# Expert tokens sorted and sent chunk by chunk instead of all at once

### Which function is being tuned?

```python
probs = softmax(xt @ router_w)                       # 1024 tokens, 8 experts
topw, topi = top_k(probs, 2)
g  = silu(einsum('td,edh->eth', xt, ew1)) * einsum('td,edh->eth', xt, ew3)
eo = einsum('eth,ehd->ted', g, ew2)                  # expert width 128
sel = take_along_axis(eo, topi[:, :, None], axis=1)
moe_out = sum(topw[:, :, None] * sel, axis=1)
sparse = rmsnorm(moe_out, moe_norm_w)

h = x + rmsnorm(attention(x) @ wo, attn_norm_w)      # dense path
dense = h + rmsnorm((silu(h @ w1) * (h @ w3)) @ w2, ff_norm_w)
out = x_residual + dense + sparse
```

### Which lines change?

The sorted list is split in two, one for items 0 to 3 and one for items 4 to 7, each with its own counts, places, owners and DRAM lists. A list has up to 15 blocks, so there are 30 blocks in eight groups. The first chunk is routed in slots 10 to 14 and sent in slots 14 to 17, its weights are loaded three blocks a slot in slots 15 to 19, and its expert blocks start in slot 18. The second chunk is routed in slots 16 and 17 and sent in slots 17 and 18; its weights go into the same 15 places, each group when the first chunk's group there is done. The sorted rows get a buffer of their own. The first chunk's results are fetched and added before the second's.

```diff
-    NS = 2 * B + NE - 1
+    NS = 2 * (B // NC) + NE - 1
...
+        xs = sb("xs", [P, NS, D])
...
-        xs = terms[:, :, :, :, :].rearrange("p f r n c -> p (f r n c)")[:, 0:NS * D].bitcast(F32)\
-            .rearrange("p (j d) -> p j d", d=D)
...
-        xs_dram = nc.dram_tensor("xs_dram", (NS * P, D), F32, kind="Internal").ap()
-        ys_dram = nc.dram_tensor("ys_dram", (NS * P, D), F32, kind="Internal").ap()
+        xs_dram = [nc.dram_tensor(f"xs_dram{c}", (NS * P, D), F32, kind="Internal").ap() for c in range(NC)]
+        ys_dram = [nc.dram_tensor(f"ys_dram{c}", (NS * P, D), F32, kind="Internal").ap() for c in range(NC)]
...
-        EARLY = {NI + GAP + 3: (0,), NI + GAP + 4: (1,), NI + GAP + 5: (2,), NI + GAP + 6: (3,), NI + GAP + 7: (4,)}
+        EARLY = {NI + GAP + 1: (0,), NI + GAP + 2: (1,), NI + GAP + 3: (2, 3), NI + GAP + 4: (4,), NI + GAP + 5: (5,),
+                 NI + GAP + 6: (6,), NI + GAP + 7: (7,)}
...
-        SENT = [(k, b) for b in range(B) for k in range(2)]
-        SEND_AT = {NI + GAP - 1: (0, 6), NI + GAP: (6, 16)}
+        SENT = [(k, t) for t in range(4) for k in range(2)]
+        SEND_AT = {14: ((0, 0, 2),), 15: ((0, 2, 4),), 16: ((0, 4, 7),), 17: ((0, 7, 8), (1, 0, 3)), 18: ((1, 3, 8),)}
+        OWN_AT = {15 + n: range(3 * n, 3 * n + 3) for n in range(5)}
+        SORTED_AT = {18: (0, 1), 19: (2, 3)}
+        CLEAR_AT = {4 + n: n for n in range(NC * NG)}
 
         def blocks_of(g):
-            return range(4 * g, min(4 * g + 4, NS))
+            return range(4 * (g % NG), min(4 * (g % NG) + 4, NS))
 
...
-            def expert_weights(g):
-                sp.wait_ge(owner_set, 1)
-                for j in blocks_of(g):
-                    row = sp.value_load(owner_i[0:1, j:j + 1], min_val=0, max_val=(NE - 1) * P)
+            def expert_weights(c, blocks):
+                sp.wait_ge(owner_set, c + 1)
+                for j in blocks:
+                    g = NG * c + j // 4
+                    if c and j % 4 == 0:
+                        sp.wait_ge(down_ready, g - NG + 1)
+                    row = sp.value_load(owner_i[0:1, c, j:j + 1], min_val=0, max_val=(NE - 1) * P)
                     sp.dma_start(ew[:, j, :], expert_w[bass.DynSlice(row, P), :]).then_inc(ew_in[g], 16)
 
             def sorted_in(g):
-                sp.wait_ge(xs_out, 16 * len(SENT))
-                sp.wait_ge(sk_ready, 2 * NI)
+                c = g // NG
+                sp.wait_ge(xs_out[c], 16 * len(SENT))
+                if c:
+                    sp.wait_ge(xe_full, g - NG + 1)
                 js = blocks_of(g)
                 sp.dma_start(xs[:, js[0]:js[-1] + 1, :],
-                             xs_dram.rearrange("(j p) d -> p j d", p=P)[:, js[0]:js[-1] + 1, :]).then_inc(xs_in[g], 16)
+                             xs_dram[c].rearrange("(j p) d -> p j d", p=P)[:, js[0]:js[-1] + 1, :]).then_inc(xs_in[g], 16)
 
             def sorted_out(g):
                 sp.wait_ge(ye_sb, g + 1)
                 js = blocks_of(g)
-                sp.dma_start(ys_dram.rearrange("(j p) d -> p j d", p=P)[:, js[0]:js[-1] + 1, :],
+                sp.dma_start(ys_dram[g // NG].rearrange("(j p) d -> p j d", p=P)[:, js[0]:js[-1] + 1, :],
                              y_sb[:, g % 2, 0:len(js) * D].rearrange("p (j d) -> p j d", d=D)).then_inc(ys_out[g % 2], 16)
 
...
+                if n in OWN_AT:
+                    expert_weights(0, OWN_AT[n])
                 at(sum_rows, item_at(n - 3))
-                if n == NI + GAP:
-                    expert_weights(0)
-            expert_weights(1)
-            expert_weights(2)
-            sorted_in(0)
-            sorted_in(1)
-            for g in range(2, NG):
-                if g > 2:
-                    expert_weights(g)
-                sorted_in(g)
+                for g in SORTED_AT.get(n, ()):
+                    sorted_in(g)
             for g in range(NG):
+                sorted_out(g)
+                expert_weights(1, blocks_of(g))
+                sorted_in(NG + g)
+            for g in range(NG, NC * NG):
                 sorted_out(g)
...
-            def send_rows(lo, hi):
+            def send_rows(c, lo, hi):
 
                 if lo == 0:
-                    pool.wait_ge(rows_set, 1)
-                    pool.wait_ge(xs_zero, 16)
-                    pool.wait_ge(ln2_ready, B)
-                for k, b in SENT[lo:hi]:
-                    n = B * k + b
-                    pool.indirect_dma_start(xs_dram[:, :], bass.IndirectOffsetOnAxis(ap=row_i[:, n:n + 1], axis=0),
-                                            xn2[:, b, :], None).then_inc(xs_out, 16)
-
-            def fetch_rows():
+                    pool.wait_ge(rows_set, c + 1)
+                    pool.wait_ge(xs_zero[c], 16 * NG)
+                    pool.wait_ge(ln2_ready, 4 * c + 4)
+                for k, t in SENT[lo:hi]:
+                    n = 4 * k + t
+                    pool.indirect_dma_start(xs_dram[c][:, :], bass.IndirectOffsetOnAxis(ap=row_i[:, c, n:n + 1], axis=0),
+                                            xn2[:, 4 * c + t, :], None).then_inc(xs_out[c], 16)
+
+            def fetch_rows(c):
 
                 for t in range(2):
-                    pool.wait_ge(ys_out[t], 16 * (NG // 2))
-                pool.wait_ge(pv_done, 2 * NI)
-                for b in range(B):
-                    for k in range(2):
-                        n = B * k + b
-                        pool.indirect_dma_start(yg[:, k, b, :], None, ys_dram[:, :],
-                                                bass.IndirectOffsetOnAxis(ap=row_i[:, n:n + 1], axis=0))\
-                            .then_inc(yg_in[b], 16)
+                    pool.wait_ge(ys_out[t], 16 * (NG // 2) * (c + 1))
+                if c == 0:
+                    pool.wait_ge(pv_done, 2 * NI)
+                for k, t in SENT:
+                    n = 4 * k + t
+                    pool.indirect_dma_start(yg[:, k, 4 * c + t, :], None, ys_dram[c][:, :],
+                                            bass.IndirectOffsetOnAxis(ap=row_i[:, c, n:n + 1], axis=0))\
+                        .then_inc(yg_in[4 * c + t], 16)
 
...
-                if n in SEND_AT:
-                    send_rows(*SEND_AT[n])
-            fetch_rows()
+                for part in SEND_AT.get(n, ()):
+                    send_rows(*part)
+            fetch_rows(0)
+            fetch_rows(1)
             for c in range(NC):
-                for t in range(0, 4, 2):
-                    pool.wait_ge(ss_m, 4 * c + t + 2)
-                    rms(2, slice(4 * c + t, 4 * c + t + 2)).then_inc(rr_m, 1)
+                pool.wait_ge(ss_m, 4 * c + 4)
+                rms(2, slice(4 * c, 4 * c + 4)).then_inc(rr_m, 1)
 
...
-                if E0 + 2 <= J < E0 + NG + 2:
-                    take_y(J - 2 - E0)
+                if 2 <= J < NC * NG + 2:
+                    take_y(J - 2)
                 if J == L0 + 3:
                     dense_squares(0)
+                    moe_squares(0)
 
...
-                if n == B:
-                    clear_sorted()
-                if n == NI + GAP - 1:
-                    route_exp()
+                at(clear_sorted, CLEAR_AT.get(n))
+                at(route_exp, {NI + GAP - 3: 0, NI + GAP: 1}.get(n))
...
-            def count_places():
-
-                pe.wait_ge(both_set, 1)
-                pe.wait_ge(consts, 5)
-                pe.wait_ge(v_ready, 2 * NP)
-                pe.matmul(f_ps[:, 0:B * NE].rearrange("p (b e) -> p b e", b=B), upper_bf[:, :], both_bf[:, :, :],
+            def count_places(c):
+
+                pe.wait_ge(both_set, c + 1)
+                if c == 0:
+                    pe.wait_ge(consts, 5)
+                pe.wait_ge(v_ready, 2 * NP if c else 2 * NP - 1)
+                own = both_bf[:, 4 * c:4 * c + 4, :]
+                pe.matmul(f_ps[:, 0:4 * NE].rearrange("p (b e) -> p b e", b=4), upper_bf[:, :], own,
                           start=True, stop=False, skip_group_check=True)
-                for b in range(B):
-                    n = B - b
-                    mm = pe.matmul(f_ps[:, NE * (b + 1):NE * (B + 1)].rearrange("p (b e) -> p b e", b=n), ones_bf[:, :],
-                                   both_bf[:, b:b + 1, :].broadcast_to([P, n, NE]),
-                                   start=False, stop=(b == B - 1), skip_group_check=True)
+                for t in range(4):
+                    n = 4 - t
+                    mm = pe.matmul(f_ps[:, NE * (t + 1):NE * 5].rearrange("p (b e) -> p b e", b=n), ones_bf[:, :],
+                                   own[:, t:t + 1, :].broadcast_to([P, n, NE]),
+                                   start=False, stop=(t == 3), skip_group_check=True)
                 mm.then_inc(placed, 1)
 
...
-                if E0 <= J < E0 + NG - 1:
-                    sorted_transpose(J - E0 + 1)
+                if J + 1 < NC * NG:
+                    sorted_transpose(J + 1)
...
+                if n == NI + GAP:
+                    count_places(1)
...
```

(205 more changed lines are left out.)

### Where does the old version spend its time?

The page is one execution under the profiler, slowest core; times in us unless marked ns, Lnnn a source line. Parts: engine busy times, 40 slices in busy tenths (PEclk is TensorE's granted clock), DMA queues, the critical chain, the costliest instruction groups (busy, mean ns, idle before and its releaser), DMA issues. The chain is left out here.

```text
span 217.7 us, 4408 instructions
## 1 busy us (share of the span) xinstructions
PE 151.8 (70%) x1569; PEld 106.5 (49%) x1569; DVE 112.2 (52%) x227; ACT 80.6 (37%) x209; POOL 111.4 (51%) x186
## 2 busy tenths in 40 slices
PE   7678989978699797957395590530498999975000
PEld 2235556656466464634253350420398998864000
DVE  4758766777426786688943022140135433237265
ACT  2214664546323365545333140023022444254130
POOL 6735975564412366664447977740002000777892
PEclk9999999999856999999957555555579999999555
DMA  6680353001931313040001153036877433112103
GB/s 197 190 287 31 86 195 136 20 16 60 279 113 53 120 50 114 28 147 2 18 12 51 33 160 110 14 85 180 255 217 209 119 94 101 36 50 54 54 2 96
DMA packets 24485, 22.18 MB, mean 102 GB/s; under 512 B 2448, under 2 KB 21136, under 8 KB 24464
## 3 DMA queue, kind: packets, MB, share of 16 engines
q1 hardware_dynamic: 19616, 16.92, 25.0%
q10 hardware_dynamic: 3824, 2.89, 4.5%
q0 software_dynamic: 1024, 2.10, 3.2%
HBM read 9.84 MB, written 4.59 MB: 66 GB/s over the span
## 5 line engine op out<-in xcount | busy, mean ns | idle before, releaser
L728 ACT ACTIVATE probs<-t_ps 128x1024 f32<-128x1024 f32 x32 | 32.7, 1023 | 42.5 <-PE t_ps L986 42.5
L1226 DVE TENSOR_REDUCE negmax<-s_ps 128x8 f32<-128x1024 f32 x30 | 36.6, 1219 | 15.8 <-PE s_ps L954 15.4
L1234 DVE RECIPROCAL rl<-l_sb 128x128 f32<-128x128 f32 x16 | 15.2, 948 | 30.0 <-DMA l_sb<-o_sb 30.0
L1003 PE MATMUL o_ps<-probs,v_flat 128*32 128x128 f32 x512 | 24.3, 319 | 4.6 <-POOL probs L533 4.6
L612 POOL DMA_INDIRECT probs<-ys_dram,row_i x16 | 15.4, 963 | 20.4 <-issue 20.4
L986 PE MATMUL t_ps<-terms 32*128 32x128 f32 x256 | 23.8, 309 | 1.3 <-DMA terms<-maxrow 1.3
L954 PEld LDWEIGHTS s_ps<-terms 31*128 31x128 f32 x240 | 16.3, 193 | 14.5 <-issue 10.1
L540 POOL TENSOR_TENSOR on<-o_sb,rl 128x256 f32<-128x256 f32 x16 | 11.6, 726 | 21.2 <-DVE rl L1234 21.1
L986 PEld LDWEIGHTS t_ps<-terms 32*128 32x128 f32 x256 | 19.1, 210 | 5.3 <-issue 5.3
L954 PE MATMUL s_ps<-terms 31*128 31x128 f32 x240 | 20.6, 292 | 1.6 <-DVE negmax L1226 1.5
L1003 PEld LDWEIGHTS o_ps<-probs,v_flat 128*32 128x32 f32 x512 | 14.2, 124 | 8.5 <-POOL probs L533 4.7
(11 more groups left out here) (202 smaller groups left out, 323.6 us busy)
## 6 DMA issues: line engine op xcount, KB each, us to landing
ew<-in_experts SPq DMA_DIRECT2D x23, 192.0 KB, 2.6
terms<-parts SPq DMA_DIRECT2D x15, 256.0 KB, 2.7
terms<-parts SPq DMA_DIRECT2D x16, 128.0 KB, 2.1
xs_dram<-zeros ACTq DMA_DIRECT2D x1, 1472.0 KB, 7.4
terms<-xs_dram SPq DMA_DIRECT2D x5, 256.0 KB, 3.4
ys_dram<-y_sb SPq DMA_DIRECT2D x5, 256.0 KB, 2.3
l_sb<-o_sb SPq DMA_DIRECT2D x32, 32.0 KB, 1.8
out<-x_sb SPq DMA_DIRECT2D x4, 128.0 KB, 1.8
```

What stands on the lines that cost most here:

```text
L728: act.activation(probs[:, i % 2, P * h:P * (h + 8)], t_ps[:, :], ACT.Exp, scale=SCALE)\
L1003: mm = pe.matmul(o_ps[32 * n:32 * (n + 1), cols(u)], v_aug[:, b, h, :], probs[:, i % 2, cols(h)], start=(a == 0), stop=(a == 1))
L1226: dve.tensor_reduce(negmax[:, i % 2, 8 * half:8 * (half + 1)], max_bank(u)[:, :].rearrange("p (h k) -> p h k", h=8), AX_X, ALU.max, negate ...
L1234: dve.reciprocal(rl[:, i % 2, :], l_sb[:, i % 2, :]).then_inc(rec_done, 1)
```

### How long did it take before?

| | us |
|---|---|
| median of 3 runs | 225.89 |
| lowest, highest | 219.81, 228.14 |
| the profiled execution | 220.0 |
| its span | 217.7 |
| busy PE, PEld | 151.8, 106.5 |
| busy DVE, ACT, POOL | 112.2, 80.6, 111.4 |

### What happened to the run time?

The edit cost 7.4% of the run time.

The changed kernel takes 241.94 us as the median of 4 runs (236.92 to 449.37), the kernel before 224.13 us beside it. The ratio is 1.0744, with a 95% interval of 1.045 to 1.1038: slower by about 7%. Some executions of most kernels here, the one of 449.37 us among them, are longer than the others for no reason that their code explains; ratios leave them out, medians hold them.

The account below looks back on a forecast made before the run. The prediction took one chain as the bound: GpSimd sends, SyncE loads, TensorE experts, GpSimd fetches, end. TensorE ending near 193 plus about 11 us behind it gave a span of about 204, hence 211 us, range 201 to 223.

Parts of the forecast that it names:

- the pace of the second chunk: Second chunk's expert groups: weights follow the first's results, four issues take about 4 us, so 5 to 5.5 us apart, not 3.34.
- near 167: Last transpose of sorted rows on TensorE: forecast near 167 us instead of 173.79.
- its forecast: Span of the whole kernel: about 204 us instead of 217.7, 6% less.
- First result near 144: Experts on TensorE: the first result was forecast near 144 us.
- the estimated 126 to 130: Start of expert work on TensorE: two slots earlier, estimated near 126 to 130 us.
- a way to about 230 us: Strongest way to slower, three effects on weight traffic, TensorE order and extra blocks: about 230 us; slower had chance 0.09.
- late maxima and sums: Attention slots: weight traffic delays the row maxima and row sums by 2 us in each of five slots.
- TensorE standing in order behind the second chunk's loads: Second chunk on TensorE: it waits in order behind that chunk's loads, at half clock; no separate size given.
- extra blocks at double cost: Expert blocks, 30 instead of 23: the extra ones cost double the 5.8 us otherwise forecast.
- The 16 fetches of the experts' results: Fetches on GpSimd: half hide under dense work, the other eight, 10 us, end before it does.
- the seven extra blocks: Expert blocks, 30 instead of 23, at 3.34 us from one group of four to the next: 5.8 us more.
- forecast 11: End of the kernel: about 11 us of VectorE and store remain behind TensorE, where 18.6 lay before.

### Why was the prediction wrong?

**What made the kernel slower.** The second chunk's four groups of expert blocks are paced by a ring through three engines, 11.4 us a turn, where the kernel before needed 3.3 to 3.6 us a group from its third on. The ring comes from program order: SyncE issued the load of the next rows behind the store of an older group's results and behind four weight loads, and TensorE did the down products (the experts' second matrix step), whose results are stored, behind the transposes that wait for those rows. The four steps from the first chunk's last transposes to the second's last took 43.6 us, where four at the old pace of 3.34 are 13.4: 30 us too many. Issuing the row load ahead of the store, nothing else changed, took the span from 236.4 to 217.9 us and the time from 7.4% slower than the kernel before to level with it (ratio 0.9991, 0.9871 to 1.0111). Cutting the ring at TensorE instead, with the down products ahead of the transposes, took the span to 221.6 us.

**The step that failed: the pace of the second chunk.** The prediction put its groups 5 to 5.5 us apart, since four weight issues take about 4 us. The issues took that (3.68 us), but the pace is SyncE's throughput only if SyncE always has something to issue. It stood waiting for half of each turn: its own part was 5.36 us of the 11.37, and the rest was transposes and down products, a copy and the landing of the rows. The term measured 9.9 to 11.4 us, and with it the last transposes came at 196.13 us instead of near 167. The prediction had said that the second chunk's weights follow the first one's results; it did not follow the line on to what those results themselves stood behind. The span missed its forecast by 32 us (236.4 against 204): 20 of them arose between the first result and the last transposes (43.0 us against 23), 9 before it, and 3 behind. Even with the ring cut at SyncE the groups came 6.4 us apart, so the term was too small without it as well, because of late weights.

**First result near 144: too early by 9 us.** The first transposes came at 131.96, close to the estimated 126 to 130, but the first down products, which give the first result, only at 153.16. The load of the third group's rows was issued at 140.79, behind the row sums of the last attention item (`l_sb`), and its up products (the experts' first matrix step) came at 149.11, behind transposes of the dense path (L922) that had waited 2.34 us for VectorE. The changed kernel's timeline, SyncE and TensorE:

```profile
140.15 0.60 SPq L434 DMA_DIRECT2D l_sb<-o_sb  x1
140.79 1.36 SPq L451 DMA_DIRECT2D xs<-xs_dram  x2
...
143.92 1.12 PE L1049 MATMUL x_ps<-ident,xs 128*128 128x128 f32 x4 [2.78 <-DMA xs<-xs_dram]
...
148.66 0.66 PE L922 MATMUL o_ps<-ident,xn 128*128 128x128 f32 x2 [2.34 <-DVE hT_lo L1352]
149.11 3.62 PE L1065 MATMUL s_ps<-xsT,ew 128*128 128x128 f32 x16
...
153.16 1.36 PE L1086 MATMUL f_ps<-ew,g_buf 128*128 128x128 f32 x8
```

Those orders were read from the trace; no run changed them.

**The parts that held.** Attention came no later for the weights loaded in its slots, up to its last scores: its last row maximum began at 109.9 us against 110.7 before, its last scores for the exponentials at 125.20 against 128.19. The prediction saw a way to about 230 us by three terms: late maxima and sums, TensorE standing in order behind the second chunk's loads, and extra blocks at double cost. The first did not show in these times; the second did, and with it the time went past that case, to 241.94 us; the third did not show either: with the row load first and twelve weight blocks in places of their own the groups came 3.9 us apart, by which the seven extra blocks cost 6.8 us, an estimate, where 5.8 was forecast. The 16 fetches of the experts' results left the end free: the last began at 219.06, before TensorE's last matmuls at 224.45. From their end to the end of the span 10.9 us remained, forecast 11. That was not luck of a late TensorE: in the kernel just named the last fetch began at 192.05, the last matmuls at 197.33, and 10.9 us remained as well.

**What the late weights cost.** With the row load issued ahead of the store the up products were still 6.4 us apart, with gaps of 4.8 us for weights before every second group. Giving twelve of the second chunk's weight blocks their own places as well brought 3.9 us a group, and the last transposes came at 171.62 us instead of 179.19. So the reuse of the weight places is a second cause behind the first. Its size is open: the two profiled spans (217.9 and 209.3) put it at 8.6 us, the medians of the two kernels (220.68 and 217.31) at 3.4.

The same gap that repeats before every group looks like a lack of buffers. The Trainium skill, on the page Perfetto Trace Analysis, section Optimization Strategy, says that such consistent bubbles can mean too little memory for the next tile. Here this is the smaller part: with the same buffers and another order the 4.4 to 7.6 us waits before the second chunk's transposes went away and the span fell by 18.5 us, and only the rest of the gain took more memory.

### What carries over to other kernels?

When the next input's load stands in one queue behind the last result's store, follow the chain once around: if the store waits for an engine that will itself stand behind that input, the pace is the sum of the ring's legs (11.37 us here), not the queue's own time (5.36). Price a queue by its throughput only after that walk. Cutting the ring took one line moved: loads that depend on nothing new go ahead of the stores, and work that frees others goes ahead of work that waits.

### What did the runs show of the hardware?

The ring also cost TensorE its clock, so each turn's own work grew. Windows of the changed kernel and, below it, of the one with the row load issued first and twelve weight blocks in places of their own (busy us of PE, PEld, DVE, ACT, POOL with the number of instructions, then the granted clock, the DMA share and GB/s):

```profile
150.00:200.00 50.00, 25.82 (x142) 25.06 (x142) 8.17 (x18) 6.92 (x15) 8.26 (x12) 0.74 0.37 105
```

```profile
150.00:200.00 50.00, 41.88 (x288) 38.28 (x287) 20.71 (x48) 17.73 (x45) 20.84 (x26) 0.95 0.45 123
```

The changed kernel was granted 0.74 of full speed there, a mix of 2.4 and 1.2 GHz, with idle times of 4.4 to 7.6 us before the transposes; with only the row load moved the same window had 0.87. The windows hold different work, so the like part is the second chunk's four groups alone: nearly the same matmuls (89 and 88) kept TensorE busy for 16.07 us at 0.76 (163.51 to 196.13) and for 10.50 us at 1.00 (160.02 to 171.62). The sixteen up products of one group took 1.95 to 3.35 us in the first, 1.95 to 2.05 in the second. The Trainium skill, TensorE: Matmul & The Clock Gate, section Loop structure matters more than you think, warns that a long wait for a DMA between matmuls lets the clock fall; the trace agrees, with these numbers.

SyncE issued four weight loads, whose addresses come from a register, in 3.68 us and twelve in 12.47, which is 1.1 us from one to the next, though one issue itself shows only 0.34; what fills the rest, the views do not show. A row load and a store with fixed addresses began 0.43 to 0.49 us apart. The landing of a 192 KB weight block took 2.5 us at the median, before 2.6, so no slowing by 30 blocks instead of 23 shows in it.
